# Decays in SBUF instead of PSUM in a four-layer Mamba stage

## The diff under test

The decays go to a ring of six SBUF tiles (`m.a_sb`). The three PSUM banks that they leave hold z (two banks, so one activation makes z of both halves and several waits on the shared banks go) and a second bank of C rows. `ACT_ORDER` is laid out anew: every state has `a0`, `carry`, `a1`, and a carry is copied four states behind, not two. The unread matmuls of attention start earlier and are two in some steps. Sizes of the scans, of the GpSimd products and of the exponentials are the same. The diff, cut to its core:

```diff
@@ -45,15 +45,15 @@
 
 BB_RING = 6
 CC_RING = 3
-C_BANKS = 1
-A_BANKS = 3
+C_BANKS = 2
+A_RING = 6
 BX_RING = 6
 H_RING = 6
 PD_RING = 3
 PP_RING = 2
 
 C_WRAP = 1
-CARRY_WRAP = 2
+CARRY_WRAP = 4
 DVE_WRAP = 1
 POOL_WRAP = 1
 U_GROUPS = ((0,), (1,), (2, 3), (4, 5), (6,), (7,), (8, 9), (10,), (11,), (12,), (13,), (14,), (15,))
...
@@ -65,15 +65,15 @@
 
 PE_ORDER = (
     (-2,), ("c", -1, "c", ("out",)), (0, ("ms",), "c"), (), (2, ("spread",), 1, "c", ("conv", 1, 0)), (), (),
-    (), (("conv", 1, 1), "c", ("conv", 0, 0), ("conv", 0, 1)), (4, ("z", 1), 3, ("z", 0)), (("bc",), "c", 5, "c"),
+    (), (("conv", 1, 1), "c", ("conv", 0, 0), ("conv", 0, 1)), (4, ("z", 1), ("z", 0), 3), (("bc",), "c", 5, "c"),
     (("low",), ("dt",), 6), (9, "c", 10, 7), ("c", 8), ("c", 13), (11, "c", 12))
 ACT_ORDER = (
-    ("a0", "a1"), ("carry", "a0", "carry", "a1"), (("lay",), "carry", "a0", "a1", ("residual",), ("skip",)),
-    ("a0", "carry", ("sq",), "a1"), ("a0", "carry", ("rstd",), "a1"), ("a0", "carry", "a1"), ("a0", "a1"),
-    ("a0", "a1"), ("carry", "a0", "carry", "a1", ("xc", 1), ("xc", 0), ("z", 1), ("z", 0)),
-    ("a0", "carry", "carry", "a1"),
-    ("a0", ("parts",), "a1"), ("a0", "carry", ("bc",), "a1"), ("a0", "a1"),
-    (("softplus",), "a0", "carry", "a1"), ("carry", "a0", "a1", "carry"), ("a0", "a1", "carry", "carry"))
+    (("lay",), "a0", "carry", "a1"), ("a0", "carry", "a1"), ("a0", "carry", "a1"), ("a0", "carry", "a1", ("skip",)),
+    ("a0", "carry", "a1", ("residual",), ("sq",)), ("a0", "carry", "a1", ("rstd",)), ("a0", "carry", "a1"),
+    ("a0", "carry", "a1"), ("a0", "carry", "a1"), ("a0", "carry", "a1"),
+    ("a0", "carry", ("xc", 1), ("xc", 0), ("z",), "a1"), ("a0", "carry", "a1"),
+    ("a0", ("parts",), "carry", "a1"), ("a0", "carry", ("bc",), "a1"), ("a0", "carry", "a1"),
+    (("softplus",), "a0", "carry", "a1"))
 DVE_ORDER = (
     ("p", "s0", "s1", "p", ("gate",)), ("s0", "s1"), ("s0", "s1", "p"), ("s0", "s1"), ("s0", "s1", "p"),
     (("hn",), "s0", "s1"), ("p", "s0", "s1"), ("s0", "s1", "p"), ("s0", "s1"),
...
@@ -88,7 +88,7 @@
 UNREAD_LAST = {5: 2, 6: 2, 7: 2, 10: 2, 11: 2}
 EARLY_PE = {3: "mean", 6: "var", 9: "spread", 12: "logits"}
 EARLY_POOL = {7: "power"}
-EARLY_ACT = {5: "square", 8: "weights0", 10: "weights1", 12: "tokens", 14: "exp"}
+EARLY_ACT = {7: "square", 9: "weights0", 11: "weights1", 14: "tokens", 15: "exp"}
 EARLY_DVE = {2: "merge", 4: "center", 7: "root", 10: "scale", 13: "shift"}
 
 CONSTS = 4
...
@@ -874,8 +874,8 @@
             own_norms()
         if u == OWN_X_AT:
             own_tokens()
-        if u > OWN_X_AT:
-            busy(pe, f, a.ps[0][:], 1)
+        if u >= OWN_NORMS_AT:
+            busy(pe, f, a.ps[0][:], 2 if OWN_NORMS_AT < u < OWN_X_AT else 1)
     busy(pe, f, a.ps[0][:], 4)
     pe.wait_ge(s.od, 1)
     for t in range(OB):
...
@@ -1230,15 +1230,12 @@
             if part == 1:
                 mm.then_inc(s.xc_ps, 1)
         elif piece == "z":
-            if kk:
-                pe.wait_ge(s.xc, HALVES * kk + 2 - h)
-            pe.matmul(bank[h] if kk else a_ps[:, h, :], m.wp[:, INNER + h * P:INNER + (h + 1) * P],
+            wait(pe, s.z, kk)
+            pe.matmul(z_ps[:, h, :], m.wp[:, INNER + h * P:INNER + (h + 1) * P],
                       m.hn[:, c * T + TAPS - 1:c * T + TAPS - 1 + T], start=True, stop=True).then_inc(s.z_ps, 1)
         elif piece == "bc":
 
             pe.wait_ge(s.xc, HALVES * (kk + 1))
-            if kk:
-                pe.wait_ge(s.z, HALVES * kk + 1)
             for i in (1, 0):
                 mm = pe.matmul(bank[1], m.wp[:, O_WX + i * WX:O_WX + (i + 1) * WX], m.xc[:, c, i, :],
                                start=(i == 1), stop=(i == 0))
...
@@ -1252,8 +1249,6 @@
                       skip_group_check=True).then_inc(s.low, 1)
         elif piece == "dt":
             pe.wait_ge(s.dtr, kk + 1)
-            if kk:
-                pe.wait_ge(s.z, HALVES * (kk + 1))
             for i in range(HALVES):
                 if i:
                     pe.wait_ge(s.bc, kk + 1)
...
@@ -1376,9 +1371,9 @@
             act.wait_ge(s.xc_ps, HALVES * kk + 2 - h)
             act.activation(m.xc[:, c, h, :], bank[h], ACT.Silu, bias=m.wp[:, O_CB + h:O_CB + h + 1]).then_inc(s.xc, 1)
         elif piece == "z":
-            act.wait_ge(s.z_ps, HALVES * kk + 2 - h)
+            act.wait_ge(s.z_ps, HALVES * (kk + 1))
             wait(act, s.gate, kk - 1)
-            act.activation(m.z[:, c, h, :], bank[h] if kk else a_ps[:, h, :], ACT.Silu).then_inc(s.z, 1)
+            act.activation(m.z[:, c], z_ps[:], ACT.Silu).then_inc(s.z, 1)
         elif piece == "parts":
             act.wait_ge(s.bcp_ps, kk + 1)
             act.activation(m.dtr[BC_ROWS:, :], bank[1][BC_ROWS:, :], ACT.Copy).then_inc(s.dtr, 1)
...
@@ -1416,8 +1411,8 @@
         if n == 0 and h == 0:
             act.wait_ge(s.delta, kk + 1)
         i = HALVES * g + h
-        wait(act, s.h, i - A_BANKS + 1)
-        act.activation(a_ps[:, i % A_BANKS, :], m.delta[:, kk % CHUNKS, h, :], ACT.Exp,
+        wait(act, s.h, i - A_RING + 1)
+        act.activation(m.a_sb[:, i % A_RING, :], m.delta[:, kk % CHUNKS, h, :], ACT.Exp,
                        scale=m.aneg[:, h * STATES + n:h * STATES + n + 1]).then_inc(s.a, 1)
 
     def skip(kk):
...
@@ -1458,7 +1453,7 @@
     act.wait_ge(s.pad, 3)
     act.activation(m.minus[:], k.ident[:], ACT.Copy, scale=-1.0).then_inc(s.sel, 1)
     act.activation(m.bc_sel[:], k.const[:, C_SEL:C_SEL + 2 * STATES], ACT.Copy).then_inc(s.sel, 1)
-    for item in (("xc", 1), ("xc", 0), ("parts",), ("bc",), ("z", 1), ("z", 0), ("softplus",)):
+    for item in (("xc", 1), ("xc", 0), ("parts",), ("bc",), ("z",), ("softplus",)):
         piece(0, item)
     carried = -CARRY_WRAP
     for kk in range(LAST + 1):
...
@@ -1509,7 +1504,7 @@
 
         c = kk % CHUNKS
         dve.wait_ge(s.y_acc, STATES * (kk + 1))
-        dve.wait_ge(s.z, HALVES * (kk + 1))
+        dve.wait_ge(s.z, kk + 1)
         dve.tensor_tensor(m.yg[:], y_ps[:], m.z[:, c], ALU.mult).then_inc(s.gate, 1)
 
     def residual(kk):
...
@@ -1531,7 +1526,7 @@
         if h == 0:
             scan_waits(g, kk, n)
         dve.wait_ge(s.a, HALVES * g + h + 1)
-        dve.tensor_tensor_scan(m.h[:, g % H_RING, h, :], a_ps[:, (HALVES * g + h) % A_BANKS, :], m.bx[:, g % BX_RING, h, :],
+        dve.tensor_tensor_scan(m.h[:, g % H_RING, h, :], m.a_sb[:, (HALVES * g + h) % A_RING, :], m.bx[:, g % BX_RING, h, :],
                                0.0 if first else m.carry[:, h, n:n + 1], ALU.mult, ALU.add).then_inc(s.h, 1)
 
     def product(i):
...
@@ -1733,7 +1728,7 @@
             return sb("m_" + name, shape, dt, scope)
         y_ps = psum("m_y_ps", [P, HALVES, T], F32, scope)
         c_ps = psum("m_c_ps", [P, C_BANKS, T], F32, scope)
-        a_ps = psum("m_a_ps", [P, A_BANKS, T], F32, scope)
+        z_ps = psum("m_z_ps", [P, HALVES, T], F32, scope)
 
 
         m.wp = mb("wp", [P, PW])
...
@@ -1753,6 +1748,7 @@
         m.xc = mb("xc", [P, CHUNKS, HALVES, T])
         m.z = mb("z", [P, CHUNKS, HALVES, T])
         m.yg = mb("yg", [P, HALVES, T])
+        m.a_sb = mb("a_sb", [P, A_RING, T])
         m.delta = mb("delta", [P, CHUNKS, HALVES, T])
         m.u = mb("u", [P, CHUNKS, HALVES, T])
 
```

More of the change, by code:

```diff
@@ L1196, in stream_rows, with mamba_tensor @@
                     s.cc[i % CC_RING], 16)
-def mamba_tensor(pe, m, s, k, still, bank, y_ps, c_ps, a_ps, rest_of_norm, scaled, early):
+def mamba_tensor(pe, m, s, k, still, bank, y_ps, c_ps, z_ps, rest_of_norm, scaled, early):
     def project(kk, piece, h=None, part=None):
@@ L1357, in mamba_tensor, with mamba_scalar @@
     return lambda: out_proj(LAST)
-def mamba_scalar(act, m, s, k, x, banks, bank, y_ps, a_ps, early):
+def mamba_scalar(act, m, s, k, x, banks, bank, y_ps, z_ps, early):
     def project(kk, piece, h=None):
@@ L1489, in mamba_scalar, with mamba_vector @@
                 early[EARLY_ACT[n]]()
-def mamba_vector(dve, m, s, l, k, ln, x, banks, bank, y_ps, c_ps, a_ps, rest_of_norm, early):
+def mamba_vector(dve, m, s, l, k, ln, x, banks, bank, y_ps, c_ps, z_ps, rest_of_norm, early):
     def project(kk, piece, h=None):
@@ L1898, in _ @@
             pe.wait_ge(s.pad, 4)
-            last_output = mamba_tensor(pe, m, s, k, x0[:, T:SEQ], bank, y_ps, c_ps, a_ps, rest_of_norm,
+            last_output = mamba_tensor(pe, m, s, k, x0[:, T:SEQ], bank, y_ps, c_ps, z_ps, rest_of_norm,
                                        lambda: pe.wait_ge(l.out, norm_done(0, CHUNKS - 1)), early_norm(0))
@@ L1951, in _ @@
                                                work_tile(bank[0], 0, step_blocks(all_tokens, 0)))}
-            mamba_scalar(act, m, s, k, xn, banks, bank, y_ps, a_ps, early)
+            mamba_scalar(act, m, s, k, xn, banks, bank, y_ps, z_ps, early)
             act.wait_ge(io.ffn, 16 * 3)
@@ L1995, in _ @@
                               work_tile(bank[c], 0, step_blocks(all_tokens, c))) for c in range(CHUNKS)]
```

(2 more changed lines are left out.)

## The computation

```python
for i in range(nl):                        # 4 layers
    h = _rms(x, norm_w[i])
    xi, z = jnp.split(jnp.einsum('bld,ed->ble', h, W_in[i]), 2, axis=-1)      # 256 channels each
    xc = _silu(conv_b[i] + causal_conv4(xi, conv_w[i]))
    delta, Bm, Cm = jnp.split(jnp.einsum('bld,ed->ble', xc, W_x[i]), [rk, rk + n], axis=-1)
    delta = jax.nn.softplus(jnp.einsum('blr,dr->bld', delta, W_dt[i]) + b_dt[i])
    deltaA = jnp.exp(delta[..., None] * -jnp.exp(A_log[i]))                   # the decays, 16 states
    BX = (delta * xc)[..., None] * Bm[:, :, None, :]
    _, hs = jax.lax.associative_scan(combine, (deltaA, BX), axis=1)           # h = decay * h + BX
    y = jnp.einsum('bldn,bln->bld', hs, Cm) + D[i] * xc
    x = x + jnp.einsum('bld,ed->ble', y * _silu(z), W_out[i])
```

## The kernel as it stood

| | us |
|---|---|
| median of 3 runs | 698.62 (698.0 to 700.44) |
| the profiled execution, its own time | 697.6 |
| its span, slowest core (core 6) | 695.8 |
| spans of the other cores | 688.6 to 695.3 |
| busy: PE / DVE / POOL / ACT | 633.2 / 556.7 / 552.7 / 423.5 |

### Profiler output for the unedited kernel

The page is one execution under the profiler, slowest core; times in us unless marked ns, Lnnn a source line. Parts: engine busy times, 40 slices in busy tenths (PEclk is TensorE's granted clock), DMA queues, the critical chain, the costliest instruction groups (busy, mean ns, idle before and its releaser), DMA issues.

```text
span 695.8 us, 6927 instructions; the slowest of 8 cores (688.6 to 695.8 us)
## 1 busy us (share of the span) xinstructions
PE 633.2 (91%) x2094; PEld 352.0 (51%) x2094; DVE 556.7 (80%) x608; ACT 423.5 (61%) x691; POOL 552.7 (79%) x246
## 2 busy tenths in 40 slices
PE   7959899889899988989989989899989999999997
PEld 4424344334344333434434434344567776668877
DVE  2169799799799889979979979999868777558346
ACT  1455845765675584684576567455548786475376
POOL 1179899999999999989999899979269999723056
PEclk7989999999999999999999999999999999997999
DMA  7052373234163240536324514310120000000000
GB/s 188 6 189 97 102 158 93 72 113 145 60 178 129 76 109 25 153 118 155 93 74 112 143 62 124 129 68 1 60 85 9 31 32 0 1 1 0 1 1 9
DMA packets 30517, 55.72 MB, mean 80 GB/s; under 512 B 4752, under 2 KB 6160, under 8 KB 30480
## 3 DMA queue, kind: packets, MB, share of 16 engines
q1 hardware_dynamic: 29616, 54.01, 27.2%
q10 hardware_dynamic: 864, 1.26, 0.6%
HBM read 54.61 MB, written 0.66 MB: 79 GB/s over the span
## 4 chain that ended last, share of the span: by engine, by line
PE 24%; POOL 8%; DVE 8%; ACT 6%; issue 4%; POOLq 0%; DVEq 0%; ACTq 0%
POOL f_gl L554 7%; PE m_y_ps L1300 4%; DVE m_h L1534 4%; PE a_kv_ps L832 2%; PE banks L1228 2%; DVE m_pd L1545 2%; PE banks L1266 1%; ACT m_a_ps L1420 1%; ACT f_g L525 1%; PE f_y_ps L446 1%; PE f_y_ps L440 1%; PE banks L1277 1%; ACT f_gh L530 1%; PE f_h_ps L416 1%; PE f_h_ps L414 1%
## 5 line engine op out<-in xcount | busy, mean ns | idle before, releaser
L1636 POOL TENSOR_TENSOR m_bx<-m_u,m_bb 128x1024 f32<-128x1024 f32 (+1 forms) x104 | 295.0, 2866 | 18.4 <-DVE m_u L1506 15.6
L1420 ACT ACTIVATE m_a_ps<-m_delta,m_aneg 128x512 f32<-128x512 f32 x256 | 173.3, 685 | 141.2 <-DVE m_h L1534 140.6
L1300 PE MATMUL m_y_ps<-m_pd,ident 128*128 128x512 f32 x352 | 168.1, 605 | 1.1 <-ACT m_y_ps L1432 1.1
L1534 DVE TENSOR_TENSOR_SCAN m_h<-m_a_ps,m_bx 128x512 f32<-128x512 f32 x128 | 147.7, 1207 | 24.7 <-ACT m_a_ps L1420 19.3
L1534 DVE TENSOR_TENSOR_SCAN m_h<-m_a_ps,m_carry,m_bx 128x512 f32<-128x512 f32 x128 | 155.3, 1265 | 14.2 <-POOL m_bx L1636 14.2
L554 POOL TENSOR_TENSOR f_gl<-f_g,f_gh 128x1024 fp32r<-128x1024 f32 (+1 forms) x48 | 105.3, 2209 | 23.4 <-ACT f_gh L530 22.9
L1300 PEld LDWEIGHTS m_y_ps<-m_pd,ident 128*128 128x128 f32 x352 | 68.3, 196 | 82.8 <-issue 74.1
L1646 POOL TENSOR_TENSOR m_pq<-m_h,m_cc 128x1024 f32<-128x1024 f32 x40 | 94.4, 2361 | 17.0 <-DVE m_h L1534 17.0
L1545 DVE TENSOR_TENSOR m_pd<-m_h,m_c_ps 128x1024 f32<-128x1024 f32 x88 | 106.1, 1206 | 1.9 <-PE m_c_ps L1313 0.6
L1313 PE MATMUL m_c_ps<-m_bc,m_bc_sel 128*128 128x512 f32 x88 | 54.6, 621 | 36.7 <-DVE m_pd L1545 36.0
L1300 PE MATMUL m_y_ps<-m_pq,ident 128*128 128x512 f32 x160 | 75.2, 592 | 0.0
(11 more groups left out here) (221 smaller groups left out, 898.3 us busy)
## 6 DMA issues: line engine op xcount, KB each, us to landing
m_bb<-rows SPq DMA_DIRECT2D x128, 256.0 KB, 4.0
m_cc<-rows SPq DMA_DIRECT2D x40, 256.0 KB, 4.8
f_w<-in_ew SPq DMA_DIRECT2D x8, 512.0 KB, 3.7
m_cw<-in_cw SPq DMA_DIRECT2D x3, 512.0 KB, 7.2
m_wp<-in_wp SPq DMA_DIRECT2D x3, 386.5 KB, 6.7
a_w<-in_aw SPq DMA_DIRECT2D x1, 538.0 KB, 3.4
x<-in_x SPq DMA_DIRECT2D x2, 256.0 KB, 6.3
m_cw<-in_cw ACTq DMA_DIRECT2D x1, 512.0 KB, 8.1
```

The source lines that it names most:

```text
L1300: mm = pe.matmul(y_ps[:, h, :], k.ident[:], p[:, h, :], start=False, stop=(at == STATES), skip_group_check=True)
L1420: act.activation(a_ps[:, i % A_BANKS, :], m.delta[:, kk % CHUNKS, h, :], ACT.Exp, scale=m.aneg[:, h * STATES + n:h * STATES + n + 1]).then ...
L1534: dve.tensor_tensor_scan(m.h[:, g % H_RING, h, :], a_ps[:, (HALVES * g + h) % A_BANKS, :], m.bx[:, g % BX_RING, h, :], 0.0 if first else m ...
L1636: pool.tensor_tensor(m.bx[:, slot:slot + w], u, bb, ALU.mult).then_inc(s.bx, 1)
```

## On the chip

The kernel now needs 38.2% more time.

The changed kernel takes 965.95 us, median of 4 runs (963.37 to 966.89), against 698.31 us before (697.4 to 700.44). The ratio is 1.3821, 95% interval 1.3779 to 1.3862: 38% slower, 268 us. The profiled execution has a span of 963.9 us on its slowest core, and its cores lie between 958.5 and 963.9.

The account below looks back on a forecast made before the run. The prediction took the SBUF port pair shared by VectorE's scans and GpSimd to bind the Mamba stage: 699 us before, plus 272 for lost overlap, plus 35 for other losses, about 1005 us, range 955 to 1055.

Parts of the forecast that it names:

- Binding engines: Mamba stage: VectorE and GpSimd both near full, 46.85 and 47.64 us of 52; PE and ScalarE have room.
- The sum: Mamba stage: scans 147.7 + 155.3 us plus GpSimd's 295.0 + 94.4 give 692 us where 420 stood, 272 more.
- the stage before: Mamba stage of the unchanged kernel, taken as roughly 420 us: eight chunks of about 52 us.
- time of the stage above the sum: Mamba stage: port time lost to DVE products, ring waits and chunk boundaries, estimated at 5% of 692, 35 us more.
- The gains on the side: Mamba stage: ScalarE freed from its ring of three banks, six halves ahead; not counted once the port binds.
- The strongest way to the other side: Mamba stage: scans, over 2 ns per column, don't exclude GpSimd; about 10 us gained, 688 us; chance of faster 0.10.

## Review

### Why the prediction was right, and where its sum was off

**The main cause.** With the decays in SBUF a scan reads two tensors from SBUF, and such a scan and a GpSimd product that reads SBUF run almost wholly one after the other. Before, the scan read one of them from PSUM and the two ran side by side. Changing only where the scan reads this input, from PSUM to a fixed SBUF tile, took the kernel from 699 to 995.57 us; having ScalarE write SBUF while the scan read PSUM left it at 697.1 us. In the changed kernel the scans' busy time went from 303.0 to 612.5 us with the shortest scan still 1.19 us. VectorE, idle for 39 us of the Mamba stage before, was idle for 2, and the stage became 270 us longer.

**Binding engines.** The prediction said that VectorE and GpSimd were both near full in the Mamba stage, so that an overlap lost there is lost time. The lost overlap did become lost time: the stage went from 454 to 724 us and the rest of the kernel kept its 200 us. But GpSimd was full without setting the pace: when it made bx for one half of the channels only, with the decays in PSUM, the stage took 449 us in place of 454. And TensorE, which the prediction said has room, was as busy as the two, 410 of the 454 us; it did not bind either, as VectorE waited 0.6 us in all for its C rows.

**The sum.** It added the scans (303.0 us) to GpSimd's bx and products (389.4 us) and set them in place of the stage. The times do add: with bx made for one half of the channels only, 138 us less of GpSimd's work, the changed kernel took 829.07 us, 137 less, while the kernel before lost none of its time by the same cut (702.15 us against 696.92). The Trainium skill, page "SBUF — State Buffer", section "Who interferes with whom", states it for a VectorE instruction with two SBUF inputs against a GpSimd instruction that reads SBUF, as the second input comes through a read interface that the two share; the runs here agree, and they show that a scan is such an instruction. That it is GpSimd's reads and not its writes no run here shows.

**The size, 1005 us forecast and 966 measured.** Three terms of the sum were off, the first the largest:

| term | forecast us | measured us | effect us |
|---|---|---|---|
| the stage before | 420, eight chunks of 52 | 454 (39.5 to 493.5), 56.4 a chunk | -34 |
| time of the stage above the sum | 35 | about 8, net (724 less 716) | -27 |
| GpSimd's u and folded weights, left out of the sum | 0 | 23.6 (16.5 + 7.1) | +24 |

Together -37, and 1005 less 37 is 968, where 966 was measured. The chunk was taken too short: the 52 us were the length of the stretch that was looked at, and from one chunk to the next it is 56.4. That these three terms account for the time to within 2 us is partly luck. 303.0 + 295.0 + 94.4 + 23.6 gives 716 of 724 us, but the 8 us left are a difference of two larger terms that the prediction did not part. In 46 us of the stage neither a scan nor GpSimd ran: of VectorE's 105.7 us of products, which read the C row from PSUM, only 67 ran while GpSimd worked. The 35 us allowed for such losses were thus not too much but too little. Against them stand about 40 us in which scans and GpSimd's operations did overlap, a few tenths of a microsecond for each hold, which the prediction put at nothing.

**The gains on the side.** The prediction held that what ScalarE gains doesn't count once scans and GpSimd exclude each other. That was too strong: with the decays' place alone changed, and the ring still three deep, the kernel took 998.61 us, 33 more than the whole change. VectorE waited there about 26 us for decays, against none in the changed kernel. On the cores compared the stage was 23 us longer and what follows it 4; which part of the change gives back how much wasn't taken apart. What the second C bank and the single z activation are worth with the decays left in PSUM stays open: the new order without those banks took 772.01 us, 96.9 us of it VectorE's waits for C rows.

**The strongest way to the other side** was that a scan, slower by the column than other operations, would not exclude GpSimd, and 688 us would follow. It does exclude GpSimd: the median scan went from 1.20 and 1.26 us to 2.54, and 153 of the 256 took over 1.3 us, where before none did.

### What to carry to other kernels

Where VectorE and GpSimd both are near full, look at where each VectorE operation reads: a two-input operation with one input in PSUM runs beside GpSimd, with both in SBUF it waits its turn, and here that cost 270 us over 256 scans. The sign is in the trace of the kernel before: the same add into x, with both inputs in SBUF, took 0.69 us with GpSimd idle and 1.24 beside it; a spread of that kind between shortest and median is worth reading before a buffer is moved. A PSUM bank that looks like mere storage can be what lets two engines run at the same time.

### What the runs showed of the hardware that was not expected

- A held operation counts as busy. In the changed kernel VectorE shows 83.9 of 84 us, and about 309 us of its 864.4 are holds; only the shortest of the kind (1.19 us against a median of 2.54) and the operation beside it with a PSUM input (1.2 us throughout) tell the hold from work.
- The hold is lopsided. A scan was held up to about 4.2 us (5.47 less 1.25), nearly the 4.5 us of a two-state bx; GpSimd's product grew at most from 2.36 to 3.28 us, less than the 1.2 us of a scan. By the Trainium skill, page "SBUF — State Buffer", section "Who interferes with whom", issue order decides who blocks; the trace agrees: a two-state bx that started at 495.78 us held the scan of 496.78 for about 3.3 us, and a bx that started at 301.18, with a scan under way, took 3.26 us in place of 2.36.
- The exclusion is not complete: where a scan and a two-state bx alternated, the pair took 5.37 us, and the two by themselves are 5.74. Over the stage about 41 us of 719 ran at the same time.
- TensorE's mean granted clock, a mixture of time at 2.4 GHz (1.0) and at 1.2 GHz (0.5), was 0.97 over the Mamba stage before and is 0.82 over it now, where the engine is busy for 497 of 724 us instead of 410 of 454; its sums of DVE products went from 605 to 713 ns each. VectorE didn't wait for them (2.0 us in front of its products).
